# A graph-attention kernel: where the first chunk's loads stand in SyncE's queue

## The edit

The loading of a chunk's indices becomes a function of its own, `load_idx`. For the first three chunks it is called ahead of the marks. For later chunks it is called just before `load`, as it was inside it. `load` issues only edges and run marks, and chunk 0's call of it stands behind the loop of table stores, no longer behind the tenth store.

```diff
+            def load_idx(c, i, q):
+                sp.dma_start(idx[:, q, :], src_t[:, bass.ds(c * TILES, TILES)]).then_inc(idx_in[q], 16)
+
+            for c in range(BUFS):
+                load_idx(c, 0, c)
+
             def load(c, i, q):
-                sp.dma_start(idx[:, q, :], src_t[:, bass.ds(c * TILES, TILES)]).then_inc(idx_in[q], 16)
                 sp.dma_start(xe[:, q, :, :], edge[bass.ds(c, 1), :, :].rearrange("a p (t f) -> (a p) t f", t=TILES)
                              ).then_inc(x_in[q], 16)
                 sp.dma_start(runs[:, q, :, :], dst_runs[bass.ds(c, 1), :, :].rearrange("a p (k e) -> (a p) k e", k=3)
...
                 sp.wait_ge(S["node_rows"], some[-1] + 1)
                 part = bass.ds(some[0], len(some))
                 sp.dma_start(table_tiles[:, part, :], rows_out[:, part, :]).then_inc(S["table_out"], 16)
-                if b == len(quad) - 4:
-                    load(0, 0, 0)
+            load(0, 0, 0)
             sp.wait_ge(S["table_out"], 16 * (len(quad) + 1))
             sp.wait_ge(S["marks_in"], 16 * 9)
             load_windows(0, 0, 0)
...
                     hold(S["proj_ready"], c * len(packs))
+                    load_idx(*after)
                     load(*after)
                     load_windows(*after)
```

## The program it belongs to

```python
h = jnp.maximum(_layernorm(x, axis=-1), 0.0)
h_src = (h @ W_src.T).reshape(n, H, D)
h_dst = (h @ W_dst.T).reshape(n, H, D)
e_src = einsum('nhd,hd->nh', h_src, attn_src)
e_dst = einsum('nhd,hd->nh', h_dst, attn_dst)
a = edge_softmax(leaky_relu(e_src[src] + e_dst[dst]), dst)
h_neigh = segment_sum(a[:, :, None] * h_src[src], dst)
h_edge = (edge_attr @ W_edge.T).reshape(-1, H, D)
e_edge = einsum('ehd,hd->eh', h_edge, attn_edge)
a2 = edge_softmax(leaky_relu(e_edge + e_dst[dst]), dst)
h_edge_agg = segment_sum(a2[:, :, None] * h_edge, dst)
out = x + h_dst + h_neigh + h_edge_agg
```

## Baseline

| | |
|---|---|
| median of 3 runs | 1049.64 us (1049.2 to 1051.14) |
| profiled execution | 1048.91 us, span 1047.1 us |
| busy share of the span | PE 86%, PEld 71%, DVE 75%, ACT 32%, POOL 72% |
| granted TensorE clock, mean | 0.96 |
| DMA over the span | 143.80 MB, mean 137 GB/s |
| chain that ended last, share of the span | POOL 69%, issue 24%, all else 2% or less each |
| SyncE issues chunk 0's three loads | 29.80 to 31.29 us |
| DMA engines from 33 to 38 us | busy share 1.00, 310 GB/s |

### Profiler output for the unedited kernel

How to read it: one execution, slowest core, us unless ns; L and a number is a source line. 1 busy time by engine, 2 the same in 40 slices (tenths; PEclk the granted TensorE clock), 3 DMA queues, 4 the chain that set the end, 5 groups by cost and what they waited for, 6 DMA issues and landing times.

```text
span 1047.1 us, 21530 instructions
## 1 busy us (share of the span) xinstructions
PE 896.9 (86%) x5548; PEld 747.5 (71%) x5548; DVE 790.5 (75%) x2141; ACT 333.8 (32%) x768; POOL 754.8 (72%) x814
## 2 busy tenths in 40 slices
PE   6669888888899889898889888979988989889896
PEld 6658777777677677677677777767767767767784
DVE  8767886776777777678677777777777867867675
ACT  6233332233233233233233323323323323332240
POOL 5477777777777777777777777777777777777760
PEclk9879999999999999999999999999999999999898
DMA  9696454454445445445445444444544544544420
GB/s 247 181 345 175 117 166 120 116 147 137 114 125 161 114 121 165 114 119 157 124 116 160 124 114 139 147 114 122 163 114 118 164 117 116 154 130 117 122 62 16
DMA packets 116171, 143.80 MB, mean 137 GB/s; under 512 B 39856, under 2 KB 97072, under 8 KB 109872
## 3 DMA queue, kind: packets, MB, share of 16 engines
q1 hardware_dynamic: 90688, 88.99, 26.7%
q0 software_dynamic: 25024, 54.50, 22.4%
q10 hardware_dynamic: 432, 0.00, 0.0%
HBM read 126.95 MB, written 16.46 MB: 137 GB/s over the span
## 4 chain that ended last, share of the span: by engine, by line
POOL 69%; issue 24%; ACT 2%; DMA 1%; DVE 1%; PE 1%; POOLq 1%; SPq 0%
POOL rows L435 69%; ACT hot_memory L677 1%; PE agg_ps L577 1%; DMA table<-hot_memory 1%; DMA xn<-x 0%; ACT he L666 0%; DMA rows<-table,idx 0%; ACT spread L652 0%; POOLq L235 0%; PE turn_ps L481 0%; PE proj_ps L493 0%; DVE bn L771 0%; POOLq L71 0%; POOL normal L419 0%; POOLq L227 0%
## 5 line engine op out<-in xcount | busy, mean ns | idle before, releaser
L435 POOL DMA_INDIRECT rows<-table,idx x782 | 738.7, 945 | 250.1 <-issue 238.0
L577 PE MATMUL agg_ps<-msg,hot_memory 128*128 128x264 f32 x1568 | 414.5, 404 | 0.3 <-DVE msg L988 0.3
L577 PEld LDWEIGHTS agg_ps<-msg,hot_memory 128*128 128x128 f32 x1568 | 292.3, 199 | 42.9 <-DVE msg L988 0.8
L531 PE MATMUL proj_ps<-w_edge_t,xe 128*128 128x132 f32 x1568 | 274.8, 312 | 0.0
L531 PEld LDWEIGHTS proj_ps<-w_edge_t,xe 128*128 128x128 f32 x1568 | 242.9, 193 | 13.0 <-ACT turned L691 0.2
L691 ACT ACTIVATE turned<-turn_ps 128x512 bf16<-128x512 f32 x196 | 117.0, 597 | 397.6 <-PE turn_ps L519 387.5
L698 ACT ACTIVATE he<-proj_ps 128x432 f32<-128x432 f32 (+1 forms) x294 | 139.0, 490 | 107.2 <-PE proj_ps L532 107.2
L532 PE MATMUL proj_ps<-window,turned 128*128 128x12 bf16 x784 | 134.5, 172 | 0.0
L519 PE MATMUL turn_ps<-ident,hot_memory 128*128 128x128 f32 x784 | 128.4, 288 | 2.2 <-DVE hot_memory L844 2.2
L919 DVE TENSOR_REDUCE scan_ps<-he 128x64 f32<-128x192 f32 x49 | 18.6, 380 | 147.5 <-DMA rows<-table,idx 138.4
L844 DVE TENSOR_TENSOR hot_memory<-wt_ps,rel 128x1024 f32<-128x1024 f32 x98 | 119.3, 1220 | 0.0
(11 more groups left out here) (110 smaller groups left out, 804.4 us busy)
## 6 DMA issues: line engine op xcount, KB each, us to landing
xe<-edge SPq DMA_DIRECT2D x49, 1024.0 KB, 5.0
rows<-table,idx POOLq DMA_INDIRECT x782
runs<-dst_runs SPq DMA_DIRECT2D x49, 192.0 KB
base_rows<-base SPq DMA_DIRECT2D x98, 64.0 KB
out<-result SPq DMA_DIRECT2D x98, 64.0 KB
table<-hot_memory SPq DMA_DIRECT2D x12, 272.0 KB, 3.9
xn<-x SPq DMA_DIRECT2D x6, 512.0 KB, 7.1
base<-xn SPq DMA_DIRECT2D x3, 1024.0 KB
```

What stands on the lines that cost most here:

```text
L435: g_.indirect_dma_start(out=rows[:, q, t, :], out_offset=None, in_=table[:, :], in_offset=bass.IndirectOffsetOnAxis(ap=idx[:, q, t:t + 1], ...
L531: pe.matmul(proj_ps[n % 2][:, o:o + ROW], xe[:, q, t, :], w_edge_t[:, :], start=True, stop=True)
L577: pe.matmul(agg_ps[s][:, 0:G * GC], hot[:, q, t, :], msg[:, t, :, :].rearrange("p g k -> p (g k)"), start=(t == s * HALF), stop=False)
```

## Measured

About level: a run takes 0.39% less time than it did.

The changed kernel takes 1045.33 us (median of 6 runs, 1044.53 to 1047.75), against 1049.38 us of the kernel before beside it (6 runs, 1048.18 to 1051.14): the ratio is 0.9961 with a 95% interval of 0.9949 to 0.9972, about 4.0 us or 0.4% less.

The account below looks back on a forecast made before the run. The prediction took POOL's gather stream to bound the kernel, its start held by the last table store's landing. 1049.6 us less 3.3 us for a faster landing was given as about 1046.4 us, range 1045.0 to 1048.4 us.

Parts of the forecast that it names:

- Step 1: POOL's gather stream, first gather to end: waits only for its own issue, so an earlier first gather brings the end forward equally.
- Step 2: Last table store before the first gather: lands in about 3.3 us (3.1 to 3.9) in place of 6.6, gaining 3.3 us.
- Step 3: Issue of the last table store, at 32.80 us: stays, because it waits for ScalarE, not for SyncE.
- Step 4: Three index loads ahead of the marks: push SyncE's early issues by about 3 x 0.5 us, absorbed before 32.80 us.
- Step 5: Chunk 0's edges: come some 3 us later, but VectorE is on base rows until 56.7 us, so no gather waits.
- The feared other side: Last table store: still takes about 6 us behind two full stores or sharing engines with edges; time 1049.2 us.

## Looking back

### Why the prediction was right, and which term was mis-sized

**The main cause.** The gain is the landing of the last table store, which the first gather waits for: 2.42 us in place of 6.60 us once the 1,024 KB of edges and 192 KB of run marks no longer stood ahead of it in SyncE's transfers. With those two loads alone put back ahead of the last three stores, it took 6.49 us and the kernel 1050.40 us, a ratio of 1.0 (0.999 to 1.0009) to the kernel before. With three loads of 8 KB in that place and the edges behind, it took 2.41 us and the kernel kept its gain (ratio 0.9953). So it is the bytes ahead of the store, not the number of issues. The Trainium skill, DMA: Bandwidth & Descriptors, "Queues, rings and completion order", says that each DMA engine takes a ring's descriptors in their order; these runs agree: 6.49 us behind the edges, 2.41 us ahead of them.

**Step 1: the gather stream carries the start to the end.** This held. The first gather moved by 4.44 us, the last by 4.29 (it starts at 1011.79 us in place of 1016.08), the median by 4.05. GpSimd waited for nothing but its own issue in between (238.0 us over 781 steps, as before).

**Step 2: the size of the landing.** This is the term that was mis-sized. It was put at 3.3 us, between 3.1 and 3.9, by the zero store of the same size and the larger stores. It measured 2.42 us, outside those bounds. Both references had landed amid other traffic: the DMA engines' busy share was 1.06 from 16 to 18 us, where the zero store was issued, and the larger stores that took about 3.9 us were issued while that share was between 1.12 (18 to 20 us) and 0.74 (24 to 26 us). From 28 to 30 us it was 0.50. The trace of the kernel before held a nearer reference that the median hid: its tenth store, four times as large and issued at 29.39 us just ahead of the edges, landed in 2.5 us. It is the least of all the table stores there (us from issue to landing, least, median, most):

```profile
DMA to landing us min/median/max: 2.5/3.9/6.6
```

So the gain was 4.05 us in place of 3.3, and 1045.33 us in place of 1046.4. The bounds on the landing allowed only 1046.1 to 1046.9 us. The time fell into the stated range of 1045.0 to 1048.4 us because that range was wider than its term, with no reason given for the rest; to that extent it was luck. In the run where the indices were issued behind the last store, 8 KB landed in 2.58 us, and in the changed kernel the two stores of 272 KB ahead of the last one in 2.40 and 2.48 us, against 2.42 us for the 68 KB: with little ahead, the time hardly went by the bytes in these runs. The Trainium skill, DMA: Bandwidth & Descriptors, "Anatomy of one DMA — SWDGE (gpsimd) path", fits about 2.0 us plus the bytes at 436 GB/s for transfers issued by GpSimd; for 68 KB that is an estimate of 2.2 us. The 2.42 us measured for this store, which SyncE issued, lies near it.

**Step 3: the store's issue does not move.** It held within 0.27 us: 32.53 in place of 32.80 us, with ScalarE's last row 0.14 us earlier. The rest is SyncE, which the prediction took to be free: in the kernel before it was on the issue of the store ahead for another 0.24 us after that row, now for 0.12 us. That small part came on top of the gain.

**Step 4: the early index loads are absorbed.** This held: they took 1.38 us of SyncE, and the last store of the changed kernel was not later. (In the two kernels with early indices and edges ahead of the last stores, ScalarE's last row came 0.5 and 0.4 us later than before the change, and the last store 0.4 and 0.7 us later. The changed kernel has the same index loads and no such delay; the cause stays open.) With the early indices kept and the edges put back, nothing was gained. With the edges moved and chunk 0's indices issued behind the last store, the first gather waited for the indices and started at 36.72 in place of 35.89 us. They matter only together with the other half, by about 0.8 us.

**Step 5: chunk 0's later edges cost nothing.** They were issued 2.7 us later, and VectorE's first reduction of chunk 0 came at 67.46 us, against 67.60 us before. The base rows held VectorE until 56.6 us there, and until 56.7 us before.

**The feared other side**, a store still slow at about 6 us behind the other stores or with the edges sharing the engines, did not come: it landed in 2.42 us, though the edges were issued 0.55 us behind it. (A landing of 6.0 us would by the prediction's own terms have given 1049.0 us, not 1049.2, and 1049.6 less 3.3 is 1046.3, not 1046.4; neither matters here.)

**Why one execution shows less.** The profiled execution of the changed kernel is only 1.2 us shorter than that of the kernel before (spans 1045.9 and 1047.1 us), while its last gather is 4.3 us earlier. Its five other executions span 1042.7 to 1043.6 us. The trace of the changed kernel shows the granted clock of TensorE near the end as follows (stretch, us, busy of PE, PEld, DVE, ACT, POOL, then clock, DMA share, GB/s), and under it the waits of VectorE at the end:

```profile
980.00:1000.00 20.00, 17.84 (x105) 15.06 (x106) 14.16 (x34) 6.26 (x14) 15.12 (x17) 0.92 0.29 71
1000.00:1020.00 20.00, 19.49 (x110) 16.15 (x109) 12.56 (x36) 6.26 (x14) 9.69 (x11) 0.83 0.22 52
```

```profile
DVE scan_ps L924 <- ACT he L703: 3.5, 1, 3.5
```

And the same stretches before the change:

```profile
980.00:1000.00 20.00, 17.14 (x95) 14.22 (x95) 15.13 (x39) 5.55 (x12) 15.13 (x17) 0.83 0.29 70
1000.00:1020.00 20.00, 19.07 (x123) 16.16 (x122) 13.63 (x41) 6.97 (x16) 13.06 (x14) 1.00 0.29 67
```

```profile
DVE scan_ps L919 <- DMA rows<-table,idx: 3.8, 1, 3.8
```

Of the clock's two levels, 2.4 GHz is the 1.00 of these rows and 1.2 GHz half of it. From 1000 to 1020 us the changed kernel's execution had a mean of 0.83, that of the kernel before 1.00. In the first the last chunk waited for the projections of TensorE and ScalarE, in the second for the last gather. Across the six profiled executions of this study, the span ends 31.0 to 31.2 us after the start of the last gather in the three with a clock of 1.00 in that stretch, and 32.2 to 34.1 us in the three at 0.83 or 0.91. One of these last is the kernel with the edges put back, so the late drop was also seen without the earlier first gather. That the drop itself is what makes those ends longer was read from the traces and not tried by itself.

### What to carry to other kernels

When a stream that sets the end waits for one small transfer, read what stands ahead of that transfer on the same issuing engine: here 1,216 KB that nobody needed for another 20 us cost 4.2 us of that transfer's landing and 4.05 us of the kernel's time. Issue such loads behind it, and whatever else the stream's first step needs (here 8 KB of indices) well ahead of it. Price the landing by a transfer that was issued with as little ahead of it (here the tenth store, 2.5 us), not by the median of those that land in traffic (3.9 us).

### What the runs showed of the hardware that was not expected

- Size hardly mattered for a transfer with little ahead of it: 8 KB of indices took 2.58 us to land, a 68 KB store 2.42 us, two stores of 272 KB 2.40 and 2.48 us.
- A stretch with a DMA busy share of 1.00 at 310 GB/s was not at a ceiling: with both chunks' loads issued ahead of the last stores, the engines moved 381 GB/s from 33 to 38 us, and the doubled load put the last store's landing back by 2.3 us (42.0 in place of 39.7 us) and not by the 4.0 us that 310 GB/s would give.
- At a busy share near 1 the rate went by what was moved: in the changed kernel 288 GB/s while table rows of 544 bytes were stored, 410 GB/s while edges were loaded in packets of 8 KB. The two differ in packet size and in direction; which of these makes the rate was not tried.
